# Attention scores as two 64-row products, one shared bank for keys, queries and values, keys spread by DMA

**Profile.** One profiled execution on the slowest core, in us unless ns is written; L12 is line 12 of the kernel. 1 busy time (PEld: TensorE's weight loads), 2 busy tenths in 40 slices (PEclk: granted clock), 3 DMA queues, 4 the chain that ended last, 5 costly groups with the idle time before them and its releaser, 6 DMA issues.

```text
span 551.2 us, 10317 instructions
## 1 busy us (share of the span) xinstructions
PE 512.7 (93%) x2884; PEld 414.6 (75%) x2884; DVE 410.3 (74%) x949; ACT 387.3 (70%) x796; POOL 302.6 (55%) x395
## 2 busy tenths in 40 slices
PE   5999999699999999999999996899999999999994
PEld 4888888477877889989777775577777777777773
DVE  1566668877767767776667767788888888888885
ACT  1578777566766677677566555787878888888783
POOL 1245546763334332322544376558878888787755
PEclk9999999889999999999999999999999999999998
DMA  5521100000000000000000000001111111111001
GB/s 149 159 58 38 55 22 0 19 1 0 1 0 0 2 1 0 0 0 1 1 1 0 21 0 20 20 19 41 39 38 38 38 38 48 54 51 38 20 21 58
DMA packets 29931, 15.29 MB, mean 28 GB/s; under 512 B 944, under 2 KB 29904, under 8 KB 29904
## 3 DMA queue, kind: packets, MB, share of 16 engines
q1 hardware_dynamic: 29408, 14.62, 9.2%
q10 hardware_dynamic: 496, 0.34, 0.3%
HBM read 10.76 MB, written 4.19 MB: 27 GB/s over the span
## 4 chain that ended last, share of the span: by engine, by line
PE 41%; ACT 15%; DVE 11%; issue 6%; POOL 4%; ACTq 0%; DVEq 0%; POOLq 0%
PE bank L895 9%; PE bank L890 8%; PE bank L891 8%; ACT early L673 6%; PE bank L998 5%; PE bank L1024 5%; PE bank L1006 4%; ACT late L590 4%; DVE late L741 3%; ACT late L649 3%; POOL state_lo L475 2%; DVE late L728 2%; ACT late L596 2%; ACT late L657 1%; DVE late L732 1%
## 5 line engine op out<-in xcount | busy, mean ns | idle before, releaser
L590 ACT ACTIVATE late<-bank,gate_bias 128x512 f32<-128x512 f32 (+1 forms) x252 | 153.0, 638 | 28.9 <-PE bank L895 26.2
L475 POOL TENSOR_TENSOR seq_lo<-late,seq_hi 128x512 f32 (+3 forms) x36 | 45.4, 1261 | 103.7 <-DVE seq_hi L746 103.7
L890 PE MATMUL bank<-seq_hi,wih_hi 128*128 (+2 forms) x252 | 96.8, 384 | 3.3 <-ACT late L590 3.1
L895 PE MATMUL bank<-seq_lo,wih_hi 128*128 (+2 forms) x252 | 93.7, 372 | 2.3 <-POOL seq_lo L501 2.3
L649 ACT ACTIVATE late<-late,neg_max 128x128 f32<-128x128 f32 x256 | 81.3, 391 | 20.6 <-DVE neg_max L833 20.5
L891 PE MATMUL bank<-seq_hi,wih_lo 128*128 (+2 forms) x252 | 93.4, 370 | 0.0
L596 ACT ACTIVATE late<-late 128x512 f32<-128x512 f32 (+1 forms) x72 | 41.9, 582 | 62.8 <-DVE late L732 32.7
L475 POOL TENSOR_TENSOR state_lo<-late,state_hi 128x512 fp32r<-128x512 f32 (+1 forms) x36 | 46.8, 1301 | 65.2 <-DVE state_hi L746 65.1
L728 DVE SCALAR_TENSOR_TENSOR late<-late 128x512 f32<-128x512 f32 (+1 forms) x72 | 60.2, 836 | 23.2 <-ACT late L590 23.0
L741 DVE SCALAR_TENSOR_TENSOR late<-late 128x512 f32<-128x512 f32 (+1 forms) x72 | 51.8, 720 | 30.9 <-ACT late L596 20.2
L998 PE MATMUL bank<-early 128*128 128x512 f32 x128 | 66.5, 601 | 0.0
(11 more groups left out here) (88 smaller groups left out, 981.7 us busy)
## 6 DMA issues: line engine op xcount, KB each, us to landing
early<-in_x SPq DMA_DIRECT2D x32, 256.0 KB, 2.8
out_x<-late SPq DMA_DIRECT2D x16, 256.0 KB, 2.2
early<-in_L_gnn_Wih SPq DMA_DIRECT2D x1, 768.0 KB, 4.9
early<-in_L_gnn_Whh SPq DMA_DIRECT2D x1, 768.0 KB, 6.6
early<-in_L_gnn_Wih SPq DMA_DIRECT2D x1, 256.0 KB, 3.2
wqkv<-in_L_gnn_W ACTq DMA_DIRECT2D x1, 192.0 KB, 4.7
w<-in_L_gnn_Wg ACTq DMA_DIRECT2D x1, 64.0 KB, 2.3
adj_nat<-in_adj SPq DMA_DIRECT2D x1, 64.0 KB, 2.2
```

Source lines behind the costliest of these rows:

```text
L475: nc.gpsimd.tensor_tensor(lo, shaped(state[:, s.stream], s.p), hi.bitcast(F32), ALU.subtract).then_inc(state_lo_made, 1)
L590: nc.scalar.activation(gates[:, s.stream, gate, 0:COLS[s.p]], bank[:, GATES_AT + gate, 0:COLS[s.p]], ACT.Tanh, bias=gate_bias[:, n:n + 1], ...
L890: nc.tensor.matmul(dst, hi, x_hi, start=start, stop=False)
L895: return nc.tensor.matmul(dst, hi, x_lo, start=False, stop=stop)
```

**Starting point.**

| | us |
|---|---|
| median of 3 executions | 553.59 (553.22 to 555.47) |
| the profiled execution | 552.97, its span 551.2 |
| PE (TensorE) busy | 512.7 (93%) |
| DVE (VectorE) busy | 410.3 (74%) |
| ACT (ScalarE) busy | 387.3 (70%) |
| POOL (GpSimd) busy | 302.6 (55%) |

**Computes.**

```python
x = _layernorm(x + _L0_gnn_ref(x, adj, Wg0, bg0, Wg1, bg1, Wih, Whh, bih, bhh))
x = _layernorm(x + _L1_gnn_ref(x, W, adj))

def _L1_gnn_ref(h, W, adj):           # H = 4, HEAD_DIM = 32
    qkv = (h @ W).reshape(Bn, Nn, 3, H, HEAD_DIM).transpose(2, 0, 3, 1, 4)
    q, k, v = qkv[0], qkv[1], qkv[2]
    mask = jnp.where(adj == 0, -jnp.inf, 0.0)
    scores = jnp.einsum('bhid,bhjd->bhij', q, k) / np.sqrt(HEAD_DIM) + mask
    attn = jax.nn.softmax(scores, axis=-1)
    out = jnp.einsum('bhij,bhjd->bhid', attn, v)
    return out.transpose(0, 2, 1, 3).reshape(Bn, Nn, OUT_DIM)
```

**Patch.** The scores of a graph become two products over 64 rows (two heads each) that write two banks, 256 columns in each, and neighbouring graphs use different pairs of banks. The array of spread keys shrinks to two head blocks for each group. ACT copies the keys once to `k_t` and counts `k_out`; four DMAs from the SyncE queue place each head's rows in `k_exp`, and `k_spread` counts these. Keys, queries and values share one bank: the query product moves to slot 2 and waits for `k_out`, ACT's query copy moves to slot 3, and the values wait for `q_out` in place of `k_spread`. The weighed values have one bank in place of two. The memsets that clear the array are smaller.

```diff
@@ -143,7 +143,7 @@
         eps = sb("eps", [128, GB])
 
 
-        early = sb("early", [128, 28 * BANK])
+        early = sb("early", [128, 25 * BANK])
         late = sb("late", [128, 18 * BANK])
 
         def part(region, at, n):
@@ -173,7 +173,8 @@
         x1 = part(early, 4, 3)
         q_t = part(early, 7, 3)
         v_aug = early[:, 10 * BANK:16 * BANK].rearrange("p (r b h w) -> p r b h w", r=3, b=GB, h=HEADS)
-        k_exp = early[:, 16 * BANK:28 * BANK].rearrange("p (r h c) -> p r h c", r=3, h=HEADS)
+        k_exp = early[:, 16 * BANK:22 * BANK].rearrange("p (r h c) -> p r h c", r=3, h=2)
+        k_t = part(early, 22, 1)[:, 0]
 
         masked = part(late, 0, 2)
         prob = part(late, 2, 2)
@@ -196,7 +197,7 @@
 
         AX, H0, U, H1 = range(4)
         GATES_AT = 4
-        TRANSPOSES, K_AND_V, Q, SCORES, PROB_T, WEIGHED = 0, 1, 2, 3, 5, 6
+        TRANSPOSES, KQV, SCORES, PROB_T, WEIGHED = 0, 1, 2, 6, 7
 
 
         carrier = sem("carrier")
@@ -252,6 +253,7 @@
         wqk_hi_made = sem("wqk_hi_made")
         wqk_lo_made = sem("wqk_lo_made")
         k_made = counter("k_made")
+        k_out = counter("k_out")
         k_spread = counter("k_spread")
         q_made = counter("q_made")
         q_out = counter("q_out")
@@ -441,11 +443,20 @@
 
 
             sp.wait_ge(h1_lo, seen(NG))
-            for g in turns(sp, -2, 2, NG - 3, NG + 1, 3):
+            for g in map(Turn, range(-2, NG + 2)):
                 if exists(g, -2):
 
                     sp.wait_ge(resid_made, seen(g.times(1, 2)))
                     sp.dma_start(by_graph(x_res), x[bass.ds(g.times(GB, 2 * GB), GB)].rearrange("b t d -> t b d")).then_inc(res_in, 16)
+                if exists(g, -1):
+                    sp.wait_ge(k_out, seen(g.times(1, 2)))
+                    sp.wait_ge(ones_made, 2 * SKIPS + 1)
+                    if g.number >= 2:
+
+                        sp.wait_ge(scores_made, seen(g.times(GB, -4)))
+                    for h in range(HEADS):
+                        rows = of(h, HD)
+                        sp.dma_start(k_exp[rows, g.ring(3, 1), h % 2], k_t[rows]).then_inc(k_spread, 16)
                 if exists(g, 2):
                     sp.wait_ge(out_made, seen(g.times(1, -1)))
                     if g.number >= NG:
@@ -477,7 +488,7 @@
                 if s.p == SKIPS and pair.number == 0:
 
 
-                    share = 18 * BANK // (2 * SKIPS)
+                    share = 12 * BANK // (2 * SKIPS)
                     at = 10 * BANK + (2 * s.k + s.stream) * share
                     nc.gpsimd.memset(early[:, at:at + share], 0.0).then_inc(ones_made, 1)
                     if s.last and s.stream == 1:
@@ -662,18 +673,16 @@
                     act.wait_ge(x1t_lo_made, seen(g.times(1, 1)))
                     nc.scalar.activation(x1_t, bank[:, TRANSPOSES], ACT.Copy).then_inc(x1t_out, 1)
                 if b == 2 and exists(g, -1):
-                    nxt = g.ring(3, 1)
                     act.wait_ge(k_made, seen(g.times(1, 2)))
+
+                    act.wait_ge(k_spread, seen(g.times(16 * HEADS, 16 * HEADS)))
+                    nc.scalar.activation(k_t, bank[:, KQV], ACT.Copy).then_inc(k_out, 1)
+                if b == 3 and exists(g, -1):
+                    act.wait_ge(q_made, seen(g.times(1, 2)))
                     if g.number >= 2:
 
                         act.wait_ge(scores_made, seen(g.times(GB, -4)))
-                    act.wait_ge(ones_made, 2 * SKIPS + 1)
-                    for h in range(HEADS):
-                        rows = of(h, HD)
-                        last = nc.scalar.activation(k_exp[rows, nxt, h], bank[rows, K_AND_V], ACT.Copy)
-                    last.then_inc(k_spread, 1)
-                    act.wait_ge(q_made, seen(g.times(1, 2)))
-                    nc.scalar.activation(q_t[:, nxt], bank[:, Q], ACT.Copy, scale=HD ** -0.5).then_inc(q_out, 1)
+                    nc.scalar.activation(q_t[:, g.ring(3, 1)], bank[:, KQV], ACT.Copy, scale=HD ** -0.5).then_inc(q_out, 1)
 
             def lstm_step(s, pair):
                 if s.p < SKIPS or pair.number == 0 or s.first and s.stream == 0:
@@ -812,7 +821,7 @@
                 if slot_exists(g, b, 4):
                     m, done = b % 2, g.times(GB, b - 3)
                     dve.wait_ge(weighed_made, seen(done))
-                    weighed = bank[:, WEIGHED + m, 0:HEADS * VW].rearrange("p (h w) -> p h w", h=HEADS)
+                    weighed = bank[:, WEIGHED, 0:HEADS * VW].rearrange("p (h w) -> p h w", h=HEADS)
 
                     nc.vector.reciprocal(rec[:, m], weighed[:, :, HD]).then_inc(rec_made, 1)
                     dve.wait_ge(rec_made, seen(done))
@@ -827,7 +836,8 @@
                     dve.wait_ge(scores_made, seen(g.times(GB, b + 1)))
 
                     dve.wait_ge(prob_made, seen(g.times(GB, b - 1)))
-                    nc.vector.tensor_tensor(by_head(masked[:, m]), by_head(bank[:, SCORES + m]),
+                    nc.vector.tensor_tensor(masked[:, m].rearrange("p (n c) -> p n c", n=2),
+                                            bank[:, SCORES + 2 * m:SCORES + 2 * m + 2, 0:2 * T],
                                             rows_of(mask[:], HEADS), ALU.add).then_inc(masked_made, 1)
                     dve.wait_ge(masked_made, seen(g.times(GB, b + 1)))
                     nc.vector.tensor_reduce(neg_max[:, m], by_head(masked[:, m]), AX_X, ALU.max,
@@ -867,7 +877,7 @@
 
                         dve.wait_ge(weighed_made, seen(g.times(GB, -8)))
                     nc.vector.tensor_copy(v_aug[:, g.ring(3), :, :, 0:HD].rearrange("p b h w -> p (b h) w"),
-                                          bank[:, K_AND_V].rearrange("p (n w) -> p n w", w=HD)).then_inc(v_out, 1)
+                                          bank[:, KQV].rearrange("p (n w) -> p n w", w=HD)).then_inc(v_out, 1)
 
             lstm_phase(dve, lstm_step, attention_slot)
             for g in attention_turns(dve):
@@ -988,15 +998,19 @@
                 if slot_exists(g, b, 0):
                     m, now = b % 2, g.ring(3)
                     if b == 0:
-                        pe.wait_ge(k_spread, seen(g.times(1, 1)))
+                        pe.wait_ge(k_spread, seen(g.times(16 * HEADS, 16 * HEADS)))
                         pe.wait_ge(q_out, seen(g.times(1, 1)))
                     if g.number == 0 and b == 1:
 
                         pe.wait_ge(gate_active[GATE_O], seen(ALL_STEPS))
 
                     pe.wait_ge(masked_made, seen(g.times(GB, b - 1)))
-                    nc.tensor.matmul(by_head(bank[:, SCORES + m]), q_t[:, now, of(b)],
-                                     k_exp[:, now, :, of(b)], start=True, stop=True).then_inc(scores_made, 1)
+                    for pair in range(HEADS // 2):
+                        rows = of(pair, 2 * HD)
+                        last = nc.tensor.matmul(bank[:, SCORES + 2 * m + pair, 0:2 * T].rearrange("p (h c) -> p h c", h=2),
+                                                q_t[rows, now, of(b)], k_exp[rows, now, :, of(b)],
+                                                start=True, stop=True)
+                    last.then_inc(scores_made, 1)
                 if slot_exists(g, b, 2):
                     m = b % 2
                     pe.wait_ge(prob_made, seen(g.times(GB, b - 1)))
@@ -1019,9 +1033,9 @@
                     if slot == 0:
                         pe.wait_ge(v_out, seen(g.times(1, 1)))
 
-                    pe.wait_ge(attended_made, seen(g.times(GB, b - 4)))
+                    pe.wait_ge(attended_made, seen(g.times(GB, b - 3)))
                     for h in range(HEADS):
-                        nc_last = nc.tensor.matmul(bank[:, WEIGHED + m, of(h, VW)], by_head(prob_t[:, m])[:, h],
+                        nc_last = nc.tensor.matmul(bank[:, WEIGHED, of(h, VW)], by_head(prob_t[:, m])[:, h],
                                                    v_aug[:, ring, slot, h], start=True, stop=True)
                     nc_last.then_inc(weighed_made, 1)
                 if b == 0 and exists(g, -1):
@@ -1036,14 +1050,15 @@
                     pe.wait_ge(v_out, seen(g.times(1, 1)))
                     if g.number == -1:
                         pe.wait_ge(wqk_lo_made, 1)
-                    product(bank[:, K_AND_V], wqk_hi[:, of(1, D)], wqk_lo[:, of(1, D)], x1t_hi[:], x1t_lo[:], True, True,
+                    product(bank[:, KQV], wqk_hi[:, of(1, D)], wqk_lo[:, of(1, D)], x1t_hi[:], x1t_lo[:], True, True,
                             (x1t_lo_made, seen(g.times(1, 2)))).then_inc(k_made, 1)
-                    pe.wait_ge(q_out, seen(g.times(1, 1)))
-                    product(bank[:, Q], wqk_hi[:, of(0, D)], wqk_lo[:, of(0, D)], x1t_hi[:], x1t_lo[:], True,
+                if b == 2 and exists(g, -1):
+                    pe.wait_ge(k_out, seen(g.times(1, 2)))
+                    product(bank[:, KQV], wqk_hi[:, of(0, D)], wqk_lo[:, of(0, D)], x1t_hi[:], x1t_lo[:], True,
                             True).then_inc(q_made, 1)
```

(4 more changed lines are left out.)

**Estimate beforehand.** PE and DVE were taken as both nearly full in a 12.6 us group of four graphs. A longer chain, less small savings, adds about 0.8 us per group, 12 us over 15 groups: 565.5 us, between 557 and 574.

**Effect.** The kernel now needs 5.5% more time.

The changed kernel takes 586.63 us (median of 4 executions, 580.56 to 591.07) where the kernel before, on the same chip, takes 554.53 (553.22 to 555.51): a ratio of 1.055, interval 1.051 to 1.0589, so about 31 us slower. One of the four executions (591.07 us) fell into a slower state of the chip and is left out of the ratio; the other three took 580.56, 585.87 and 587.39 us. The profiled execution took 580.56 us, its span 578.8; against the span of before, 551.2, that is 27.6 us.

What follows compares the result with a forecast made beforehand.

Steps and rivals of the forecast that it cites:

- the values behind the query copy: Attention stage: values wait for the query copy, behind exponentials and probability copy; third maximum to next mask add, 2.92 to 4.0-4.4 us.
- The single bank of weighted values ties PE to DVE further, mostly inside this slack.: Attention stage: one bank for weighed values makes PE wait more for DVE, mostly within existing slack; no size given.
- DMAs spread the block while PE works on.: Attention stage: ACT's four key copies, 2.37 us, become one of about 0.60; DMAs spread the keys during PE work.
- the overlap: Attention scores: two 64-row products in different banks may overlap; a graph's 0.86 us in the chain becomes 0.43 to 0.86.
- the rest of the turn: Attention turn outside the maximum-to-mask-add stretch: DVE's own dense work, 9.7 us, may shrink by 0.2 to 0.4 us.

**Why the prediction was right in direction and wrong in size.**

The forecast was 565.5 us, between 557 and 574: slower, by 12 us. The kernel is about 31 us slower.

The main cause is the banks that the two 64-row products need. They take four of the eight banks for scores, so keys, queries and values share one, and the weighed values have one in place of two. A turn over four graphs goes from 12.53 to 14.15 us in the mean of eleven, with PE and DVE no busier than before, and from the first scores to the last, 15 turns, this makes 23.5 of the 27.6 us between the two profiled spans. With the DMAs left out the changed kernel's turn stays as it is (14.08 us in the turn shown); with two banks of weighed values given back (on a form with one 128-row product) it falls from 14.37 to 13.59, and the time from 585.1 to 571.7, which is inside the forecast range. Of the some 20 us by which the forecast is short, the turns make about 12 (1.6 us more in place of 0.8, in each of 15); the rest is the stage before the turns (3.8 us) and, likely, the clock (last point below).

Point by point:

- **Right: the values behind the query copy.** The prediction said that the query copy moves behind the exponentials and the probability copy, that PE's values and the next scores stand behind it, and that the stretch from the third graph's maximum to the next group's mask add grows from 2.92 us to 4.0 to 4.4. With two banks of weighed values this chain is just what the trace shows, 4.37 us. (By its own terms a turn would grow by 0.7 to 1.3 us; the 0.8 that it took lies in the lower part.)
- **Wrong: "The single bank of weighted values ties PE to DVE further, mostly inside this slack."** This is the step that failed: a wait was put at nothing without being followed. PE's weighing of the values waits 0.78 us for DVE's division, since the one bank must be read before it is written again. Behind the weighing in PE's order come the query product, the fourth graph's scores and the transposes. So the transposes, not the exponentials, end last before ACT's probability copy, which idles 0.60 us for them; the stretch is 4.97 us. The single bank costs 0.78 us of a turn (14.37 against 13.59), about 13 us in all. Which engine idles isn't the question; what stands behind the wait in that engine's order is.
- **Wrong, though it hardly shows in the changed kernel: "DMAs spread the block while PE works on."** Put into the kernel before by itself, the DMA spread makes it 16.7 us slower (571.17 us): 4.03 us pass from the end of the key copy to the scores, and PE stands idle 1.19 us of it. With the shared bank added the turn is 13.59 us, with the DMA spread alone 13.38: two ways to nearly the same turn, and the single bank of weighed values comes on top. So giving back the weighed values' bank returns the turn to 13.6 us and not to 12.5. What the shared bank would cost without the DMAs and with two banks of weighed values wasn't run.
- **Right, small: the overlap.** A graph's scores go from 0.86 to 0.63 us in the chain of waits, inside the 0.43 to 0.86 forecast; the two products together gain 0.29 us of a turn.
- **Right: the rest of the turn.** It was to shrink by 0.2 to 0.4 us and shrank by 0.34 in the turns shown, from 9.54 to 9.20 (the prediction's 9.7 was 12.6 less 2.92; the turn up to that mask add measured 12.46).
- **Left out: the stage before the turns, and the clock.** There the first query product waits for the key copy, which stands in ACT's order behind an LSTM operation that waits for DVE, and the products that follow come at 0.43 us in place of 0.23 for 4 us, as the clock is at its lower level. Together that is 3.8 us. Two other executions of the changed kernel take 585.87 and 587.39 us at a mean granted clock of 0.966 and 0.968, where the profiled one took 580.56 at 0.979. They have no trace; in the trace of the kernel without the DMAs, with the same turn, the clock is at its lower level from 560 us on and the span is 4.5 us longer. That such stretches make the rest of the 31 us is likely, not shown. What makes the clock fall is open: in the changed kernel the product at 332.43 already runs slowly, after a wait of 2.07 us for POOL that the kernel before has too, without the fall. The six other kernels that were run, each with a part of the change, have the fall at the same place (granted clock 0.66 to 0.83 from 330 to 340 us, 1.00 in the kernel before), the one with the DMAs alone and the one without them among them, so it needs neither the DMAs nor the shared banks.

Giving the weighed values half a bank each doesn't get round the wait. The Trainium skill (PSUM — Partial Sum Buffer, section "PSUM bank collisions raise a hardware error") states that two engines must not use one bank in the same partitions at the same time, not even in different columns. By that the two halves of the weighed values' bank can't serve as two buffers, though they have room for it. No run here shows such a collision; all kernels here keep the engines apart by waits.

**What to carry to other kernels.**

Count banks, or buffers of any kind, before you split a product: what the split takes away from other stages can cost more than it gains, here 0.29 us of a turn gained and 0.78 lost to one of the banks alone. For each wait that a shared buffer adds, follow the engine's own order behind it to the next engine that needs one of those results; idle time on an engine that isn't full tells nothing yet. And price a move from an engine to the DMA queue by the time from the last producer to the landing, issues included, not by the engine time that it saves.

**What the runs showed of the hardware.**

- Four DMAs of 64 KB from one queue took 2.41 us to issue, one after another, and each landed 2.0 us after its issue began: 3.8 us from the first issue to the last landing for what ACT's four copies did in 2.37.
- Two fp32 products over different halves of the rows, in different banks, overlapped only in part as they followed each other in PE's order: 0.63 us in the chain of waits, where the one product over all rows took 0.86 and half would be 0.43.
- DVE's division of 128 by 128 values took 290 to 292 ns with its first operand in PSUM, and 291 to 961 ns with both operands in SBUF. One that took 0.91 us began at 478.33 during a GpSimd instruction (477.82 to 479.09) and ended 0.15 us behind it. The Trainium skill (GPSIMD Engine Reference, section "1. Specifications") says that GpSimd shares its interface to SBUF with VectorE and contends with its instructions that have two inputs in SBUF. The numbers here agree with it, but no run here shows GpSimd to be the reason: another division, at 486.42, took 0.30 us beside GpSimd work (486.15 to 487.48).
